# Scattering a sorted edge list into adjacency tables: 128 neighbouring edges per scatter, or every 416th

**Profile.** One profiled execution on the slowest core, in us unless ns is written; L12 is line 12 of the kernel. 1 busy time (PEld: TensorE's weight loads), 2 busy tenths in 40 slices (PEclk: granted clock), 3 DMA queues, 4 the chain that ended last, 5 costly groups with the idle time before them and its releaser, 6 DMA issues. The chain is left out here.

```text
span 6877.0 us, 68008 instructions
## 1 busy us (share of the span) xinstructions
PE 5025.8 (73%) x21099; PEld 3434.0 (50%) x21099; DVE 2765.6 (40%) x5212; ACT 2086.6 (30%) x4033; POOL 1509.0 (22%) x1742
## 2 busy tenths in 40 slices
PE   2420139546799896879997799994876779898798
PEld 1310018431177785766775123233764568685576
DVE  8331000239821203872124898976861120202311
ACT  5000000127811002552222687883541100102122
POOL 1567662233165261100000211110101100000000
PEclk9855559767999998988998898997988989899899
DMA  9200004354400253540001444433533244250000
GB/s 381 101 1 1 14 22 137 92 168 150 123 1 0 65 138 119 187 130 2 0 0 40 144 160 134 159 105 129 185 93 109 76 122 132 73 139 26 29 0 19
DMA packets 388733, 637.01 MB, mean 93 GB/s; under 512 B 108260, under 2 KB 196832, under 8 KB 383008
## 3 DMA queue, kind: packets, MB, share of 16 engines
q1 hardware_dynamic: 351296, 627.40, 28.7%
q0 software_dynamic: 37216, 7.08, 0.7%
HBM read 529.09 MB, written 105.20 MB: 92 GB/s over the span
## 5 line engine op out<-in xcount | busy, mean ns | idle before, releaser
L1119 PE MATMUL l2g_a_agg_acc<-all_x,l2g_a_h 128*65 128x512 f32 (+1 forms) x1400 | 645.6, 586 | 22.6 <-ACT l2g_a_agg_flat L1144 21.1
L814 PE MATMUL l3g_agg_acc<-l3g_rows,l3g_agg_counts 128*128 x2500 | 558.1, 387 | 4.6 <-DMA l3g_agg_counts<-table 4.3
L814 PEld LDWEIGHTS l3g_agg_acc<-l3g_rows,l3g_agg_counts 128*128 128x128 f32 x2500 | 485.4, 195 | 75.6 <-issue 6.9
L370 POOL DMA_INDIRECT table<-first_count,first_cell x416 | 413.0, 993 | 346.0 <-issue 295.7
L370 POOL DMA_INDIRECT far<-all_nil,all_far_cell x416 | 406.1, 976 | 369.5 <-ACTq L48 127.0
L1217 DVE SCALAR_TENSOR_TENSOR all_x<-all_x,l2g_a_agg_counts 128x512 f32<-128x512 f32 (+1 forms) x700 | 405.0, 626 | 116.2 <-ACT all_x L1167 115.6
L814 PE MATMUL l0g_agg_acc<-first_h,l0g_agg_counts 128*128 x1250 | 322.9, 411 | 153.9 <-issue 128.9
L1156 ACT ACTIVATE l2g_a_agg_z<-l2g_a_agg_z 128x512 f32<-128x512 f32 (+1 forms) x700 | 344.3, 538 | 140.8 <-PE l2g_a_agg_z L1099 115.6
L814 PEld LDWEIGHTS l0g_agg_acc<-first_h,l0g_agg_counts 128*128 128x128 f32 x1250 | 255.6, 206 | 220.6 <-issue 186.4
L1167 ACT ACTIVATE all_x<-l2g_a_agg_z 128x512 f32<-128x512 f32 (+1 forms) x700 | 353.3, 567 | 0.1
L370 POOL DMA_INDIRECT table<-all_count,all_cell x256 | 254.4, 994 | 346.5 <-PEq L48 197.6
(11 more groups left out here) (710 smaller groups left out, 9010.7 us busy)
## 6 DMA issues: line engine op xcount, KB each, us to landing
l3g_agg_counts<-table SPq DMA_DIRECT2D x250, 320.0 KB
l2g_a_agg_counts<-table SPq DMA_DIRECT2D x300, 256.0 KB, 4.6
table<-counting_eye_rows SPq DMA_DIRECT2D x25, 1600.0 KB, 38.2
l0g_agg_counts<-table SPq DMA_DIRECT2D x125, 320.0 KB
l1g_agg_counts<-table SPq DMA_DIRECT2D x125, 320.0 KB
l2g_a_agg_mask<-far SPq DMA_DIRECT2D x50, 800.0 KB, 4.4
l1g_gat_agg_counts<-table SPq DMA_DIRECT2D x150, 256.0 KB, 4.7
l2g_b_agg_counts<-table SPq DMA_DIRECT2D x150, 256.0 KB, 4.6
```

The lines of the kernel that those rows point to most:

```text
L370: pool.indirect_dma_start(self.table, bass.IndirectOffsetOnAxis(ap=self.cell[:, b, p:p + 1], axis=0), self.count(b, p), None, bounds_check ...
L814: last = pe.matmul(acc[:, j, 0:width], counts[:, u, j * P:(j + 1) * P], rhs(k * gt + u, 0), start=False, stop=False, skip_group_check=True)
L1119: pe.matmul(to, rhs(t, r * per + h), p[:, u % n_p, 0:n], start=(t == 0), stop=(t == nt - 1), skip_group_check=True).then_inc(summed, 1)
```

**Timings so far.**

| | before |
|---|---|
| time, median of 3 runs (lowest to highest) | 6851.17 us (6843.7 to 6871.02) |
| the profiled execution: its own time, and the span of its profile | 6879.01 us, 6877.0 us |
| mean granted TensorE clock, share of full speed | 0.859 |
| TensorE busy | 5025.8 us (73%) |
| VectorE busy | 2765.6 us (40%) |
| ScalarE busy | 2086.6 us (30%) |
| GpSimd busy | 1509.0 us (22%) |
| scatters into `table1`: 416, from, to | 198.5 to 786.6 us |
| scatters into `table2`: 256, from, to | 800.7 to 1387.7 us |
| scatters into `far1`: 416, from, to | 1395.0 to 2589.3 us |
| GpSimd busy per scatter, median | 971 to 974 ns |
| DMA: bytes moved, mean rate | 637.01 MB, 93 GB/s |

**Computes.**

```python
def _scatter_add(tgt, idx, src, axis=0):
    return tgt.at[idx].add(src)

def _segment_sum(src, seg, n):
    return jax.ops.segment_sum(src, seg, n)
...
edge_index = jnp.stack([src, dst])
x = x + _L0_gnn_ref(_layernorm(x, axis=-1), edge_index, L0_gnn_W_gcn, L0_gnn_b_gcn, L0_gnn_W_V)
x = x + _L0_ffn_ref(_layernorm(x, axis=-1)[None], ..., L0_ffn_edge_index)[0]
x = x + _L1_gnn_ref(_layernorm(x, axis=-1), edge_index, ...)
...
    # in a graph layer
    agg = jax.ops.segment_sum(x[src], dst, num_segments=n)
```

**Change tried.** The transposes go. For the long list VectorE writes the sorted cells, the counts and the transposed cells into three staging tiles of 128 x 512; ScalarE stores their first 104 rows to device memory as flat lists and loads them back as 128 rows of 416, so that partition p holds the entries 416 p to 416 p + 415. For the short list the sorted rows, 128 of 256, are used as they are. Scatter j takes column j, which is every 416th (every 256th) entry of the sorted list. The numbers of scatters stay (416, 256, 416). The fill of `far1`, which SyncE issued right after that of `table2`, now waits until the last of the three lists is back.

```diff
@@ class Order
-        self.full = -(-n_edges // sorted_cols)
+        self.full = self.given * P // sorted_cols
...
+        self.staged = [s.sb(f"staged_{k}{w}", [P, w], dt) for k, dt in (("cell", U32), ("count", F32), ("far", U32))
+                       ] if w == 512 else None
@@ sort_edges, TensorE
-        n += 7
-        pe.wait_ge(step, n)
-        for b in range(nb):
-            pe.transpose(pt[:, 0, b * P:(b + 1) * P], o.same[:, b * P:(b + 1) * P], c.ident[:])
-        for b in range(nb):
-            last = pe.transpose(pt[:, 1, b * P:(b + 1) * P], o.first[:, b * P:(b + 1) * P], c.ident[:])
-        last.then_inc(cells_ps, 1)
         if indeg is not None:
             indeg.pe_sum(pe, "act", indeg.first + 6, last_one=True)
-            pe.wait_ge(step, steps_before(8) + (2 + 2 + 3 + depth) + (1 + 7) + 7 + 9)
-            pe.wait_ge(cells_ready, 2)
-            for b in range(nb):
-                last = pe.transpose(pt[:, 0, b * P:(b + 1) * P], o.near_key[:, b * P:(b + 1) * P], c.ident[:])
-            last.then_inc(cells_ps, 1)
@@ sort_edges, ScalarE
-        act.wait_ge(cells_ps, 1)
-        act.activation(count[:].rearrange("p b n -> p (b n)"), pt[:, 1, 0:w], ACT.Copy).then_inc(cells_ready, 1)
+        if spread is not None:
+            for some, gone, back in ((((0, cell), (1, count)), away, cells_in), (((2, far_cell),), far_away, far_in)):
+                for i, _ in some:
+                    act.wait_ge(cells_ready, i + 1)
+                    act.dma_start(spread[i].rearrange("(p c) -> p c", c=w), o.staged[i][0:o.full, :]).then_inc(gone, 16)
+                act.wait_ge(gone, 16 * len(some))
+                for i, to in some:
+                    act.dma_start(to[:], spread[i].rearrange("(p c) -> p c", p=P)).then_inc(back, 16)
+            act.wait_ge(far_in, 16)
@@ sort_edges, VectorE
-        mark(dve.scalar_tensor_tensor(out=o.first[:], in0=runs, scalar=1.0, in1=o.first[:], op0=ALU.add, op1=ALU.add))
-        dve.wait_ge(cells_ps, 1)
-        dve.tensor_copy(cell[:].rearrange("p b n -> p (b n)"), pt[:, 0, 0:w]).then_inc(cells_ready, 1)
+        cell_to, count_to = (cell, count) if spread is None else o.staged[0:2]
+        dve.tensor_copy(cell_to[:], o.same[:]).then_inc(cells_ready, 1)
+        dve.scalar_tensor_tensor(out=count_to[:], in0=runs, scalar=1.0, in1=o.first[:], op0=ALU.add, op1=ALU.add
+                                 ).then_inc(cells_ready, 1)
...
-            dve.wait_ge(cells_ps, 2)
-            dve.tensor_copy(turned_cell[:].rearrange("p b n -> p (b n)"), pt[:, 0, 0:w]).then_inc(cells_ready, 1)
+            dve.wait_ge(step, n)
+            dve.tensor_copy(o.staged[2][:], dst).then_inc(cells_ready, 1)
@@ class Scatter
-        self.n = o.blocks * o.full
+        self.n = o.given
...
-            b, p = self.o.column(j)
-            pool.indirect_dma_start(self.table, bass.IndirectOffsetOnAxis(ap=self.cell[:, b, p:p + 1], axis=0),
-                                    self.count(b, p), None, bounds_check=self.o.n_pad * self.o.n_pad - 1,
+            pool.indirect_dma_start(self.table, bass.IndirectOffsetOnAxis(ap=self.cell[:, j:j + 1], axis=0),
+                                    self.count(j), None, bounds_check=self.o.n_pad * self.o.n_pad - 1,
                                     oob_is_err=False).then_inc(self.landed[k % 2], 16)
@@ build, GpSimd in the first stage
-                pool.wait_ge(sems[5], 2)
+                pool.wait_ge(cells_in, 32)
                 scatter1.run(pool, 0, at[0])
@@ build, SyncE in the first stage
                 set_table(sp, 1, table2, N2)
                 sp.wait_ge(void_set, 4)
+                sp.wait_ge(far_in, 16)
                 for t in range(T):
```

More of the change, by code:

```diff
@@ L126, in banks, with sort_edges @@
         self.few = s.ps(f"few{self.w}", [P, 2, 512])
[L128 to L137, removed]
+def sort_edges(nc, c, block, o, ids, sems, ready, more, cell, count, indeg=None, degree=None, far_cell=None, spread=None):
+    step, turned, copied, few_ps, cells_ready, away, cells_in, far_away, far_in = sems
     n_start = 4 if indeg is None else 5
@@ L1826, in build @@
     far1 = far1_cells[:, 0].rearrange("(r n) -> r n", n=NP)
+    spread = [nc.dram_tensor(f"spread_{k}", (NCH1 * P,), dt, kind="Internal").ap()
+              for k, dt in (("cell", U32), ("count", F32), ("far", U32))]
     far2 = nc.dram_tensor("far2", (N2, N2), BF16, kind="Internal").ap()
@@ L1838, in build @@
         order1, order2 = Order(E1, NP, 512), Order(E2, N2, 256)
-        far_cell = top.sb("far_cell", [P, order1.blocks, P], U32)
-        cell2 = top.sb("cell2", [P, order2.blocks, P], U32)
-        count2 = top.sb("count2", [P, order2.blocks, P])
+        far_cell = top.sb("far_cell", [P, order1.given], U32)
+        cell2 = top.sb("cell2", [P, order2.given], U32)
+        count2 = top.sb("count2", [P, order2.given])
         nil = top.sb("nil", [P, 1], BF16)
@@ L1861, in build @@
         z0 = first.sb("z", [P, T, D])
-        cell1 = first.sb("cell1", [P, order1.blocks, P], U32)
-        count1 = first.sb("count1", [P, order1.blocks, P])
+        cell1 = first.sb("cell1", [P, order1.given], U32)
+        count1 = first.sb("count1", [P, order1.given])
         n_far = 3 * T - 2
-        scatter1 = Scatter(order1, table1, cell1, lambda b, p: count1[:, b, p:p + 1], landed[0], (table_set[0], 16 * T), 16, 2)
-        scatter2 = Scatter(order2, table2, cell2, lambda b, p: count2[:, b, p:p + 1], landed[1], (table_set[1], 16 * T2), 8, 1)
-        scatter_far = Scatter(order1, far1_cells, far_cell, lambda b, p: nil[:], far_landed, (far_set, 16 * n_far), 8, 1)
+        scatter1 = Scatter(order1, table1, cell1, lambda j: count1[:, j:j + 1], landed[0], (table_set[0], 16 * T), 16, 2)
+        scatter2 = Scatter(order2, table2, cell2, lambda j: count2[:, j:j + 1], landed[1], (table_set[1], 16 * T2), 8, 1)
+        scatter_far = Scatter(order1, far1_cells, far_cell, lambda j: nil[:], far_landed, (far_set, 16 * n_far), 8, 1)
         at = (12, 38, 66, 70, 100, 130)
@@ L1882, in build @@
         order2.buffers(counting)
-        order = ("step", "turned", "copied", "few_ps", "cells_ps", "cells_ready")
+        order = ("step", "turned", "copied", "few_ps", "cells_ready", "away", "cells_in", "far_away", "far_in")
         def set_table(eng, g, table, n_pad):
@@ L1898, in build @@
             sems = sems[len(counted):]
+            cells_in, far_in = sems[6], sems[8]
             @block.gpsimd
@@ L1979, in build @@
             sort_edges(nc, c, block, order1, (ids[0][:, 0, :], ids[0][:, 1, :]), sems, ready, more, cell1, count1,
-                       indeg, degree, far_cell)
+                       indeg, degree, far_cell, spread)
         sorting.__exit__(None, None, None)
```

**Predicted.** The prediction took barriers between stages to bound the kernel up to about 1400 us. It summed 6851 - 195 - 20 + 40 = 6676 us, said 6690 us as some loss may stay, and expected between 6630 and 6890 us.

**After the run.** Change in run time: +0.74%.

| | before | after |
|---|---|---|
| time, median of 10 runs each (lowest to highest) | 6863.77 us (6833.03 to 6880.12) | 6915.45 us (6895.31 to 6928.29) |
| ratio, 95% interval | | 1.0074 (1.0054 to 1.0095): slower, by less than 1% |
| span of the profile | 6877.0 us | 6914.8 us |
| the stage behind the first begins its work | 218.76 us | 260.69 us |
| last scatter into `table1` begins | 786.6 us | 828.9 us |

The kernel is slower by 0.74%, some 50 us (37 to 65 us by the interval). The two traces part once, at the end of the first stage, by 41.9 us, and stay apart by 34 to 43 us from there on, 37.8 us at the end. The first aggregation takes as long as before: 477.4 us instead of 478.7 us.

The account below looks back on a forecast made before the run.

Parts of the forecast that it names:

- This term of the sum: End of the first stage: the third table's fill, begun only when the third list is back, costs 40 us.
- the scatters keep their number and their 1.27 us: Second sort: GpSimd's scatters set its end and stay at 1.27 us each, so it does not shrink.
- the transposes and the round trip nearly cancel: First stage: the transposes taken away and the round trip through memory added cancel within a few us.
- The step that failed: First aggregation: neighbouring cells in one scatter slow TensorE; spreading them ends the stage near 1100 us, giving about 195 us.
- The 20 us expected from the shorter stages: Stages before 414 us, which crawl in places too: spreading the cells gives perhaps 20 us more.
- The other side: First aggregation: 4-byte scatters as such cause the crawl, it stays, only the later fill is felt: 6890 us; slower 0.22.

**Why the prediction was wrong.**

The forecast was 6690 us, 174 us faster than the median of before; measured were 6915.45 us, 50 us slower.

**The cause of the measured outcome is the later fill of the third table.** Before, its 20.5 MB went out beside the sort, and its last issue was at 217.29 us; after, it starts at 205.49 us, once the third list is back, and ends at 259.18 us. GpSimd stands still for 44.55 us, the next stage begins 41.9 us later, and as GpSimd's scatters set the end of the second sort nothing makes it up. The wait alone, put on the old kernel, gave a ratio of 1.0053 (1.0028 to 1.0079) and moved that stage from 218.8 to 259.4 us; with the wait taken out of the changed kernel the ratio was 1.0022 (0.9995 to 1.0049). The 41.9 us lie within the 37 to 65 us of the measured loss; whether anything else adds to them is not resolved.

**This term of the sum was right.** It was priced at 40 us, from the bytes of the fill and the 392 GB/s of the stretch before, with a stage ending near 258 us; 41.9 us and 260.7 us were measured. (Its own terms, 208 us and 52 us, add up to 260 us.) So was the step that the scatters keep their number and their 1.27 us, and that the transposes and the round trip nearly cancel: the first scatter came 3.1 us later.

**The step that failed: "I read the loss as caused by 128 neighbouring cells in one scatter, and the change spreads exactly those."** The loss is a crawl: beside scatters the first aggregation ran its matmuls far slower, with idle time that nothing in the profile explains. The step carried 195 of the 215 us of gain. With the cells of every scatter 256 or 416 entries apart TensorE managed 15 matmuls in 40 us as before, and the aggregation took 477.4 us instead of 478.7 us. The rows that led there showed an aggregation crawling beside the second table's scatters, and matmuls of an expert layer (2100 to 2200 us) not crawling beside the third's. The two tables differ in where their cells lie, but the stages also differ in what GpSimd did ahead of them, and that was not looked at.

**What decides in its place is how densely the scatters are sent, in the stage ahead too.** The scatters of the first table go out one every 1.27 us with no wait for a landing. With them sent 8 at a time with a wait (about 1.5 us each) and nothing else changed, the aggregation took 300.2 us and the kernel 6751.59 us beside 6873.95 us, ratio 0.9832 (0.9775 to 0.9888). With the second table's scatters sent at the fast pace instead, the crawl lasted through all 200 of them and the aggregation took 540.7 us. With 200 scatters fewer ahead, so that 55 us without scatters lay before the aggregation, it took 301.4 us. Spreading the cells leaves the pace alone. The runs changed the pace and the number of scatters in flight together and do not tell them apart. It looks like something that builds up at the fast pace and goes off at the slow one in 150 us or more, but what it is stays open: it is not scatters that have yet to land, and with 140 more of them ahead the crawl lasted no longer.

**The 20 us expected from the shorter stages** rested on the same step and did not come either: from the stage behind the first to the last scatter of the first table the kernel took 568.2 us after (260.7 to 828.9 us) and 567.8 us before (218.8 to 786.6 us).

**The other side was named, and its mechanism held in part:** the crawl stays and the later fill is felt, with 6890 us. It blamed scatters of 4-byte cells as such. With 2-byte scatters beside it the aggregation took 467.7 us, and with 4-byte ones at the slow pace, there and ahead, 300.2 us, so 4-byte scatters as such do not make the crawl. Its price was right, but from the 6851 us of three runs; on the 6863.77 us of ten runs it gives 6903 us. Given 0.22, it deserved more, since the loss of 40 us was read from the order of the work, and the gain from one comparison of two stages that differ in more than the cells.

**What to carry to other kernels.**

When a fill or a load is made to wait for the last data of a stage, price the idle DMA time that this leaves open ahead, and look at who waits at the stage's end: 20.5 MB moved from beside a sort to behind it delayed all that follows by 41.9 us. A slowdown of several engines at once beside many small DMAs calls for a look at the pace and the number in flight, over the stages ahead as well, before any theory of addresses. Here the whole kernel was faster with a wait after every 8 scatters than without waits (ratio 0.9832), though the first table's scatters ended 55 us later for it.

**What the runs showed of the hardware that was not expected.**

- Beside a steady stream of indirect DMAs of 128 single cells, one every 1.27 us, TensorE slows down by a factor of 12, to 15 matmuls in 40 us instead of 187, and VectorE in a sort by a factor of 4, to 13 instructions in 20 us instead of 57. Most of the lost time has no wait that the profile names. Timeline after, TensorE in the crawl, matmuls 2.8 us apart and more:

```profile
941.38 0.58 PE L807 MATMUL l0g_agg_acc<-first_h,l0g_agg_counts 128*128 x1 [2.21 <-issue]
944.18 0.58 PE L807 MATMUL l0g_agg_acc<-first_h,l0g_agg_counts 128*128 x1 [2.22 <-issue]
946.99 0.59 PE L807 MATMUL l0g_agg_acc<-first_h,l0g_agg_counts 128*128 x1 [2.23 <-issue]
```

- GpSimd keeps its 1.27 us through most of the crawl. Only in the last 56 us of the first table's scatters (730 to 786 us in the kernel before) does it slow too, to exactly 1.40 us, half of the 2.8 us between the matmuls above:

```profile
743.21 1.09 POOL L370 DMA_INDIRECT table<-first_count,first_cell  x1 [0.30 <-issue]
744.61 1.09 POOL L370 DMA_INDIRECT table<-first_count,first_cell  x1 [0.30 <-issue]
```

- The DMA engines are busy for 0.05 of the time in the crawl, so it is no lack of bandwidth. The granted clock is at 0.50, the 1.2 GHz level, but it is not the reason: at that level a matmul takes 0.58 us, not 2.8 us.
- The crawl has a memory. At one scatter every 1.5 us it begins to lift only 150 to 170 us into the aggregation, and it takes 160 to 250 us until TensorE is near its full pace. It comes back after a pause of 14 us ahead of that stage, and not after one of 55 us. At 1.27 us it comes back some 15 to 30 us after a pause of 12 us (kernel before, 297 to 390 us).
- What builds up is open. No scatter is late to land (43.3 us of waits for landings in the crawl, 49.0 us without it), and from 812 to 1000 us in the kernel before the two instruction queues moved 3 packets, so a wait for instructions before every matmul is unlikely. It could still be elsewhere in the DMA path, or in the records that the engines write of their work. If it is the records, an execution without them would not crawl, and the window of 8 would gain nothing there; no run here shows it. The Trainium skill, "NOTIFIC — the notification-queue block", sections "Interfaces" and "Overflow: three behaviours, one of which stalls the engine", says that the block that delivers the engines' records can hold back their producers when an internal FIFO fills or, in one of its modes, when a queue is full. No run here shows that it did.
